# Writing out the batch loops of two attention stages, and placing each product with V around other TensorE work

**Profile.** How to read it: one execution, slowest core, us unless ns; L and a number is a source line. 1 busy time by engine, 2 the same in 40 slices (tenths; PEclk the granted TensorE clock), 3 DMA queues, 4 the chain that set the end, 5 groups by cost and what they waited for, 6 DMA issues and landing times.

```text
span 2382.2 us, 56644 instructions
## 1 busy us (share of the span) xinstructions
PE 1916.3 (80%) x18888; PEld 1429.7 (60%) x18888; DVE 1650.1 (69%) x4757; ACT 1169.9 (49%) x2094; POOL 826.1 (35%) x863
## 2 busy tenths in 40 slices
PE   2888887888886599999458888888888838999990
PEld 1455545545554599999424545444444428999990
DVE  4468867766776677777654677777767766777772
ACT  1456545544553366666215555455545525666660
POOL 0002212212224466666500022222222254666664
PEclk9699979878898799999758999999999968999995
DMA  3000000000000577666610000000000016776667
GB/s 99 3 3 17 17 12 18 17 12 17 12 17 22 176 227 231 232 231 227 181 31 2 3 17 17 16 11 15 16 11 15 17 50 220 228 235 230 225 211 218
DMA packets 127735, 211.96 MB, mean 89 GB/s; under 512 B 16456, under 2 KB 97994, under 8 KB 127178
## 3 DMA queue, kind: packets, MB, share of 16 engines
q1 hardware_dynamic: 109898, 172.74, 22.8%
q0 software_dynamic: 17408, 35.95, 4.4%
q10 hardware_dynamic: 256, 1.07, 0.2%
HBM read 167.49 MB, written 42.24 MB: 88 GB/s over the span
## 4 chain that ended last, share of the span: by engine, by line
PE 37%; issue 24%; POOL 15%; DVE 14%; ACT 6%; DMA 2%; DVEq 1%; POOLq 0%; SPq 0%; ACTq 0%
POOL y_by_token L596 10%; PE ps_scores L1395 6%; DVE negmax L1011 5%; PE ps_scores L1386 4%; PE ps_o L1464 4%; PE ps_scores L1431 4%; POOL probs L591 4%; PE ps_scores L1439 3%; DVE negmax L1013 3%; PE ps_scores L1399 3%; ACT probs L672 2%; PE ps_work L1347 2%; PE ps_o L1467 2%; PE ps_scores L1487 2%; PE ps_work L1325 1%
## 5 line engine op out<-in xcount | busy, mean ns | idle before, releaser
L1011 DVE TENSOR_REDUCE negmax<-ps_scores 128x4 f32<-128x512 f32 x256 | 177.1, 692 | 348.2 <-PE ps_scores L1439 332.4
L596 POOL DMA_INDIRECT y_by_token<-probs,y_row x288 | 339.7, 1180 | 164.8 <-POOL probs L591 117.3
L672 ACT ACTIVATE probs<-ps_scores 128x1536 f32<-128x1536 f32 x256 | 372.0, 1453 | 25.9 <-PE ps_scores L1443 25.8
L636 ACT ACTIVATE gelu<-ps_scores,w 128x256 f32<-128x256 f32 x576 | 242.0, 471 | 244.4 <-PE ps_scores L1232 243.2
L895 DVE SCALAR_TENSOR_TENSOR probs<-ps_scores,w,gelu 128x256 f32<-128x256 f32 x576 | 252.3, 479 | 153.2 <-ACT gelu L636 153.2
L1230 PE MATMUL ps_scores<-moe_hi 128*128 128x256 f32 x1152 | 351.0, 305 | 4.0 <-DVE moe_lo L918 4.0
L548 POOL DMA_INDIRECT x_by_slot<-rows,slot_now x256 | 257.7, 1007 | 273.5 <-DVE rows L1148 209.8
L1232 PE MATMUL ps_scores<-moe_hi,moe_lo 128*128 128x256 f32 x1152 | 326.6, 283 | 0.0
L1231 PE MATMUL ps_scores<-moe_lo,moe_hi 128*128 128x256 f32 x1152 | 326.4, 283 | 0.0
L1013 DVE TENSOR_REDUCE negmax<-ps_scores 128x4 f32<-128x1024 f32 x256 | 311.0, 1215 | 0.0
L1241 PE MATMUL ps_scores<-w,probs 128*128 128x128 f32 x2304 | 304.3, 275 | 2.0 <-DVE probs L895 2.0
(11 more groups left out here) (213 smaller groups left out, 4501.1 us busy)
## 6 DMA issues: line engine op xcount, KB each, us to landing
w<-in_experts SPq DMA_DIRECT2D x144, 836.0 KB, 4.4
x_slots<-x_by_slot SPq DMA_DIRECT2D x144, 130.0 KB, 4.4
w<-y_by_token SPq DMA_DIRECT2D x64, 256.0 KB, 3.9
y_by_token<-probs,y_row POOLq DMA_INDIRECT x288, 3.2
qk_stack<-negmaxT SPq DMA_DIRECT2D x256, 8.0 KB
x_by_slot<-rows,slot_now POOLq DMA_INDIRECT x256, 2.4
out<-x SPq DMA_DIRECT2D x4, 1024.0 KB, 9.7
x_by_slot<-in_no_rows ACTq DMA_DIRECT2D x8, 130.0 KB, 3.5
```

The lines of the kernel that those rows point to most:

```text
L596: pool.indirect_dma_start(out=y_by_token, in_=y[:, par, s_, :], in_offset=None, out_offset=bass.IndirectOffsetOnAxis(ap=y_row[:, par, s_:s ...
L672: nc.scalar.activation(probs[:, u % 2, :], scores, ACT.Exp).then_inc(a.exp, 1)
L1011: nc.vector.tensor_reduce(negmax[:, 0, u ^ 1, :], ps[:, 0, :].rearrange("p (j k) -> p j k", j=G), AX.X, ALU.max, negate=True).then_inc(a.m ...
```

**Old kernel.**

| what | value |
|---|---|
| median of 3 runs | 2386.48 us (2385.92 to 2396.76) |
| profiled execution: its time, its span | 2384.33 us, 2382.2 us |
| TensorE matmuls busy (PE) | 1916.3 us, 80% |
| VectorE busy (DVE) | 1650.1 us, 69% |
| ScalarE busy (ACT) | 1169.9 us, 49% |
| GpSimd busy (POOL) | 826.1 us, 35% |
| granted TensorE clock, mean | 0.902 of full |
| the same, 200 to 400, 400 to 600, 600 to 800 us (stage a) | 0.91, 0.83, 0.82 |
| the same, 1350 to 1500, 1500 to 1700, 1700 to 1900 us (stage b) | 1.00, 0.96, 0.98 |
| TensorE busy, 1500 to 1700 us | 165.14 us of 200 |
| VectorE busy, 1500 to 1700 us | 142.33 us of 200 |
| DMA of the instruction queues | 1.57 and 0.63 MB |

**Task.**

```python
x = x + attn_a(layernorm(x))      # causal, 16 heads of 8, bias, mixed K
x = x + ffn(layernorm(x))         # router, top 2 of 8 experts, F = 512
x = x + attn_b(layernorm(x))      # causal, window of 128
x = x + ffn(layernorm(x))

# in both attentions, for each head of each batch
scores = where(allowed, q @ k.T * scale, -inf)   # 256 x 256
attn = softmax(scores, axis=-1)
out = attn @ v                                   # the product with V
y = concat_heads(out) @ Wo.T
```

**Change tried.** The hardware loops of the attention stages go on TensorE, VectorE, ScalarE and GpSimd: the steps of all batches are written out. SyncE keeps its loop. On TensorE, `pv_round` is now called twice in each round: a first call, with the waits, does the four wide matmuls straight after `oT_round`, `y_round`, `xnT_round` or `v_round`; a second call does the four near ones where all eight were before, and signals `probs_used`. Between the two stand `stack_round` (u = 0 and 1), the router's matmuls, `negmax_round` and `qk_round` (u = 2), and `xrT_round` and `heads_round` (u = 3). No matmul is added or removed.

```diff
-                for b in range(-SPAN, 2 * SPAN):
-                    free = step(b, b % SPAN, free)
-                with pe.Fori(2, NB // SPAN - 1) as i:
-                    for k in range(SPAN):
-                        free = step(SPAN * i + k, k, free)
-                for b in range(NB - SPAN, NB + 5):
+                for b in range(-SPAN, NB + 5):
                     free = step(b, b % SPAN, free)
...
-                def pv_round(b, u, par):
-
-                    pe.wait_ge(a.exp, 4 * b + u + 1)
-                    if u == 0:
-                        pe.wait_ge(a.v, b + 1)
-                        if later(b):
-                            pe.wait_ge(a.pv, b)
+                def pv_round(b, u, par, near):
+
+                    if not near:
+                        pe.wait_ge(a.exp, 4 * b + u + 1)
+                        if u == 0:
+                            pe.wait_ge(a.v, b + 1)
+                            if later(b):
+                                pe.wait_ge(a.pv, b)
...
                     for j in range(G):
-                        mm(out_t[j * VW:(j + 1) * VW, :], v_of(0, u, j), pr[:, 512 + j * S:512 + (j + 1) * S],
-                           start=(u == 0), stop=False, skip_group_check=True)
-                    for j in range(G):
-                        last = mm(out_t[j * VW:(j + 1) * VW, P:S], v_of(1, u ^ 1, j), pr[:, j * P:(j + 1) * P],
-                                  start=False, stop=True, skip_group_check=True)
-                    last.then_inc(a.probs_used, 1)
+                        if near:
+                            last = mm(out_t[j * VW:(j + 1) * VW, P:S], v_of(1, u ^ 1, j), pr[:, j * P:(j + 1) * P],
+                                      start=False, stop=True, skip_group_check=True)
+                        else:
+                            mm(out_t[j * VW:(j + 1) * VW, :], v_of(0, u, j), pr[:, 512 + j * S:512 + (j + 1) * S],
+                               start=(u == 0), stop=False, skip_group_check=True)
+                    if near:
+                        last.then_inc(a.probs_used, 1)
...
                     pair_round(b, 0, k)
                     if live(b - 2):
                         free = oT_round(b - 2, (k - 2) % 2, free)
+                    if live(b - 1):
+                        pv_round(b - 1, 3, (k - 1) % 2, False)
                     if live(b + 2):
                         free = stack_round(b + 2, 0, free)
                     if live(b - 1):
-                        pv_round(b - 1, 3, (k - 1) % 2)
+                        pv_round(b - 1, 3, (k - 1) % 2, True)
 
                     pair_round(b, 1, k)
                     if live(b - 2):
                         free = y_round(b - 2, free)
+                    if live(b):
+                        pv_round(b, 0, k % 2, False)
                     if live(b + 2):
                         free = stack_round(b + 2, 1, free)
                     if live(b):
-                        pv_round(b, 0, k % 2)
+                        pv_round(b, 0, k % 2, True)
...
```

More of the change, by code:

```diff
@@ L576, in step @@
                             scatter(b - 5, i, (k - 5) % 2, j)
-                for b in range(-SPAN, 2 * SPAN):
-                    step(b, (b - 5) // 2, b % SPAN)
-                with pool.Fori(2, NB // SPAN - 1) as i:
-                    for k in range(SPAN):
-                        step(SPAN * i + k, 2 * i + (k - 5) // 2, k)
-                for b in range(NB - SPAN, NB + 5):
+                for b in range(-SPAN, NB + 5):
                     step(b, (b - 5) // 2, b % SPAN)
@@ L1527, in step @@
                         free = xnT_round(b + 4, k, free)
+                    if live(b):
+                        pv_round(b, 1, k % 2, False)
                     if live(b + 1) or e and (live(b - 3) or live(b - 4)):
@@ L1538, in step @@
                     if live(b):
-                        pv_round(b, 1, k % 2)
+                        pv_round(b, 1, k % 2, True)
                     pair_round(b, 3, k)
@@ L1543, in step @@
                         free = v_round(b + 1, (k + 1) % SPAN, free)
+                    if live(b):
+                        pv_round(b, 2, k % 2, False)
                     if e and live(b - 2):
@@ L1549, in step @@
                     if live(b):
-                        pv_round(b, 2, k % 2)
+                        pv_round(b, 2, k % 2, True)
                     return free
                 free = None
-                for b in range(-SPAN, 2 * SPAN):
-                    free = step(b, b % SPAN, free)
-                with pe.Fori(2, NB // SPAN - 1) as i:
-                    for k in range(SPAN):
-                        free = step(SPAN * i + k, k, free)
-                for b in range(NB - SPAN, NB + 5):
+                for b in range(-SPAN, NB + 5):
                     free = step(b, b % SPAN, free)
```

**Estimate beforehand.** The prediction took TensorE's order of work, with its waits and loop jumps, to bound the attention stages. The split's 60 us and the jumps' 25 us made 85 us off, giving 2298 us, range 2262 to 2335.

**Effect.** The kernel now needs 2.4% less time.

The changed kernel takes 2331.18 us (median of 4 runs, 2326.81 to 2335.47) against 2389.05 us for the kernel before; the ratio is 0.9757, 95% interval 0.9732 to 0.9781. The 58 us lie inside the range that was given, but they came in other parts than forecast.

A forecast was written before the change was run, and what follows sets the result against it.

The forecast's parts named there:

- TensorE's order of work and not its load set the step: Attention stages: TensorE, though busiest, stands still each round for VectorE or ScalarE to release a PSUM bank, ready work queued behind.
- The split saves 1.1 us a step in rounds 0, 2 and 3 and nothing in round 1: Attention steps: the wide half hides in TensorE's gaps, 0.46 us each in rounds 0 and 2, 0.17 us in round 3.
- The split is worth 60 us in time: Both attention stages, 32 steps each: 1.1 us a step makes 70 us, taken as 60 since some meets the next wait.
- In round 1 nothing comes of the split: Round 1: the wide half hides in the 0.63 us wait for y, but the 0.9 us stack-copy wait ends no earlier.
- The jumps back of the loops cost 8 times 3.1 us, 25 us: Both attention stages: four TensorE issue waits of 3.1 us per stage, all on the path, go when loops are written out.
- Stage a's clock might rise with fewer gaps, a few us: Attention stage a: its clock of 0.82 to 0.91 may rise, counted at a few us and mainly as spread.
- the way to 2425 us: Attention stages: each of 40 formerly looped steps stalls 3.1 us for code, 124 us in all; slower by over 0.5%: 0.03.

**Why the total was in range and two of its terms were not.**

The main cause of the measured outcome: writing out the loops makes the kernel faster by 73 us, as each of the eight jumps back stopped TensorE for some 3 us and let its clock fall behind the stop; and the split adds nothing to it in time, because the step that it shortens lets TensorE's clock fall to half again and again behind an idle time of 1.38 us in round 1. With the loops alone written out the kernel took 2313.7 us (ratio to the kernel before 0.970, 0.965 to 0.975), with both parts 2331.2 us (0.976, 0.973 to 0.978). With both parts and the idle time filled by matmuls that add zeros it took 2233.7 us (0.937, 0.932 to 0.941), so the split's own gain is real and was lost to the clock. That the total still fell inside the range is luck: the loops took 73 us off where 25 were forecast, the split put 17 us on where it was to take 60 off, and two errors of 48 and 77 us left 58 us where 85 were counted. All kernels, with TensorE's idle time in round 1 (its waits for ScalarE's copy of y and for the stack copies; a single number is the one wait that both have become), the full clock step of stage b, the granted clock and the length of stage b from its first copy of y to its last:

| kernel | idle in round 1, us | step at full clock, us | clock in stage b | stage b, us | time, us |
|---|---|---|---|---|---|
| before | 0.7 + 0.9 | 20.7 | 0.98 | 631.5 | 2386 |
| split, loops kept: steps outside the loops, in them | 1.38, 1.31 | 19.5, 19.7 to 19.8 | 0.93 | 631.0 | 2377 |
| loops written out, no split | 0.5 + 1.0 | 20.5 | 1.00 | 607.2 | 2314 |
| changed kernel | 1.38 | 19.5 | 0.91 | 630.0 | 2331 |
| changed, product whole in round 1 | 0.5 + 1.0 | 19.5 | 0.98 | 593.5 | 2277 |
| changed, idle time filled | 0.40 | 19.5 | 1.00 | 581.0 | 2234 |
| changed, 4 matmuls more in round 3 | 1.38 | 20.0 | 0.97 | 611.4 | 2316 |
| changed, 8 more in round 3 | 1.38 | 20.4 | 0.99 | 612.2 | 2298 |
| changed, 16 more in round 3 | 1.38 | 21.3 | 0.95 | 657.1 | 2418 |
| loops written out, split in round 1 alone | 1.38 | 20.5 | 1.00 | 607.1 | 2309 |
| the same, 8 more in round 3 | 1.38 | 21.4 | 0.94 | 659.9 | 2412 |

Point by point:

- That TensorE's order of work and not its load set the step: right. Matmuls that add zeros in its idle time cost nothing and made the kernel faster.
- The split saves 1.1 us a step in rounds 0, 2 and 3 and nothing in round 1: right at full clock. Against the loops written out alone the step of stage b went from 20.5 to 19.5 us, while round 1 kept its length. In stage a, where a step of 19.0 us became 18.5, it was half of that: there the wait for the row maxima ahead of the stack matmuls of round 0, which the wide half was to fill whole, still took 0.61 us a step, 0.77 us before.
- The split is worth 60 us in time: wrong, and this is the step that failed. With the loops kept it brought 10 us, and on top of the written-out loops nothing: stage b went from 607.2 to 630.0 us. Some 27 steps at 1.0 us less should have taken 27 us off; 23 us came on, so the falls of the clock cost about 50 us in stage b. The term took the gain from rows at full clock and asked of a smaller wait only how long it is, not what two idle times do when the work between them goes.
- In round 1 nothing comes of the split: right for the path, wrong for the outcome. TensorE's two idle times of 0.5 and 1.0 us there became one of 1.38 us, and the falls follow it. With the product whole in round 1 alone, all else as changed, the kernel took 2277.0 us, 54 us less.
- The jumps back of the loops cost 8 times 3.1 us, 25 us: the mechanism was right, the size three times too small; the loops alone gave 73 us, 24 us of them in stage b and 44 us in stage a (637.3 to 593.2 us). The 3.1 us of a jump are only TensorE's own stop. In stage b a step with a jump took 4 to 5.5 us more than its neighbours, since the clock fell behind the stop, and in stage a, where half clock lasted longer behind it, as much as 10 us more.
- Stage a's clock might rise with fewer gaps, a few us: it went from 0.89 to 0.91. Stage b's clock, of which nothing was forecast, fell from 0.98 to 0.91.
- Written-out code might arrive too slowly (the way to 2425 us): it did not happen. In the attention stages of the kernels without loops TensorE's longest wait for issue is 0.3 us.

What decides whether an idle time of 1.38 us brings a fall is its place in time. With that idle time in every step, steps of 20.4 and 20.5 us had hardly a fall in stage b, 19.5, 21.3 and 21.4 us had many, and 20.0 us had one in exactly every third step. Activity doesn't order these: eight matmuls more took the falls away and sixteen brought them back. This fits a clock that is decided at moments of its own, which a step of some lengths meets always at the same place and a step of other lengths at all places in turn. The traces bear it out. In the clock's own record in each trace all rises and falls lie, to 0.004 us, on moments at equal distances; at most of these moments nothing changes. The steady steps of stage b, in the six kernels with written-out loops and that idle time, hold 144 idle times of 1.38 us. Of these 44 ended between 0.9 us before and 0.1 us after such a moment, and 38 of the 44 were followed by a fall at it. Of the other 100 none was, and no other fall came there. In the changed kernel alone, with one step length of 19.5 us, it was 12 of 14, and none of the other 10. With the split in round 1 alone (steps of 20.5 us) all 24 ended within 0.4 us of one place between two such moments, outside that stretch.

The Trainium skill, page "TensorE: Matmul & The Clock Gate", Part 1 (The HAM clock gate), says that the window of activity that the hardware observes is free-running and doesn't restart with the kernel; the third-step pattern and the counts above agree. The same page's table names the lower level the idle or cold state; here it came in a stretch in which TensorE was busy 497 of 535 us, and the measurement decides. That the place in time is the cause is read from these counts and from the step lengths; no run moved the steps in time with all else left alone. In stage a the counts are 49 falls behind 51 idle times inside that stretch and 4 behind 93 outside it, but the clock of whole stages is less clear. With 1.38 us of idle time its clock was 0.91 at steps of 18.5 us, 0.98 at 18.7 us and 0.88 at 19.6 us, and 1.00 with the idle time filled at 18.5 us, which fits; but with the loops alone written out, and no idle time above 1.0 us in round 1, it was 0.95, and which of its other waits does that stays open.

**What to carry to other kernels.**

Work that is moved out of one place to fill a wait leaves a hole where it stood: if two short idle times of TensorE merge into one, look at the granted clock before believing the sum. Price a removed stall with the slower steps behind it, by comparing whole steps with and without it, and not by its own row. And where a cycle of work repeats at a fixed length, a few matmuls that add zeros in its longest idle time can be worth more than the work that was saved (2331 to 2234 us here), while the same matmuls elsewhere can do either.

**What the runs showed of the hardware that was not expected.**

- An idle time of 1.38 us in a TensorE stream that is otherwise dense was followed by half clock, though not each time: in the changed kernel stretches that made single steps 1.6 or 4.7 us longer.
- Steps of 20.5 us with that same idle time ran a whole stage without a fall; at 20.0 us every third step had one. In the steady steps of stage b 38 of the 44 idle times that ended between 0.9 us before and 0.1 us after one of the clock's own moments brought a fall, and none of the 100 others. Eight small matmuls at the end of a step took the time from 2331 to 2298 us, sixteen to 2418 us.
- A jump back of a hardware loop stopped VectorE for 3.05 us with nothing to wait for, and the whole step grew by 4 to 5.5 us in stage b. Writing out 20 of 32 steps in both attention stages had no cost in code arrival that the traces show.
